# The softmaxes' exponentials divided by their sums on ScalarE, head by head, in place of one product of VectorE

**Trace summary.** One profiled execution on the slowest core, in us unless ns is written; L12 is line 12 of the kernel. 1 busy time (PEld: TensorE's weight loads), 2 busy tenths in 40 slices (PEclk: granted clock), 3 DMA queues, 4 the chain that ended last, 5 costly groups with the idle time before them and its releaser, 6 DMA issues. The chain is left out here.

```text
span 3604.8 us, 73779 instructions
## 1 busy us (share of the span) xinstructions
PE 3125.4 (87%) x21419; PEld 2248.9 (62%) x21419; DVE 2834.2 (79%) x13532; ACT 2171.8 (60%) x5256; POOL 2374.8 (66%) x2411
## 2 busy tenths in 40 slices
PE   4645789999999999999999999999999999999763
PEld 3533566666666666666666666666666666666542
DVE  5747678888888888889888888888888888895323
ACT  1003566677677767667667666776677767666410
POOL 1034777777777777777777777777777777777203
PEclk9998899999999999999999999999999999999855
DMA  4111444444444444444444444444444544455212
GB/s 125 44 29 52 126 125 130 133 133 133 131 135 133 133 137 134 135 132 135 131 135 132 134 130 133 133 133 132 134 133 133 136 132 137 133 140 141 68 28 35
DMA packets 250077, 430.78 MB, mean 120 GB/s; under 512 B 81913, under 2 KB 83108, under 8 KB 248928
## 3 DMA queue, kind: packets, MB, share of 16 engines
q1 hardware_dynamic: 181088, 289.10, 27.0%
q0 software_dynamic: 68608, 137.08, 16.4%
HBM read 421.15 MB, written 5.24 MB: 118 GB/s over the span
## 5 line engine op out<-in xcount | busy, mean ns | idle before, releaser
L647 POOL DMA_INDIRECT mem<-in_kv_table,row_now x2048 | 2201.2, 1075 | 675.8 <-issue 598.6
L1720 PE MATMUL psD<-mem,weight 128*128 128x128 f32 x8192 | 1131.7, 283 | 23.7 <-ACT kv_tok L1402 20.5
L1720 PEld LDWEIGHTS psD<-mem,weight 128*128 128x128 f32 x8192 | 1033.5, 194 | 168.2 <-issue 59.8
L1382 ACT ACTIVATE weight<-psF 128x512 f32<-128x512 f32 x1024 | 618.5, 604 | 585.0 <-PE psF L1714 582.0
L1712 PE MATMUL psF<-mem,pick 128*128 128x512 bf16 x3072 | 835.4, 381 | 0.0
L1311 ACT ACTIVATE mem<-mem,w_now 128x128 f32<-128x128 f32 x1024 | 354.9, 403 | 126.9 <-DMA mem<-in_kv_table,row_now 88.9
L1714 PE MATMUL psF<-mem,forbid_b 128*128 128x512 bf16 x1024 | 390.6, 381 | 37.7 <-ACT mem L1375 37.7
L1712 PEld LDWEIGHTS psF<-mem,pick 128*128 128x128 bf16 x3072 | 301.2, 99 | 136.3 <-issue 3.5
L1375 ACT ACTIVATE mem<-psH,lowest 128x512 bf16<-128x512 f32 x512 | 352.5, 688 | 0.0
L1375 ACT ACTIVATE mem<-psA,lowest 128x512 bf16<-128x512 f32 x512 | 351.9, 687 | 0.7 <-PE psA L1703 0.7
L975 DVE TENSOR_TENSOR mem<-mem 128x1024 f32<-128x1024 f32 (+2 forms) x384 | 297.3, 774 | 7.4 <-ACT mem L1311 5.2
(11 more groups left out here) (398 smaller groups left out, 5544.0 us busy)
## 6 DMA issues: line engine op xcount, KB each, us to landing
mem<-in_kv_dense SPq DMA_DIRECT2D x1024, 256.0 KB
mem<-in_kv_table,row_now POOLq DMA_INDIRECT x2048
mem<-in_L_tok_leaf_ids SPq DMA_DIRECT2D x4, 2048.0 KB, 10.6
mem<-in_L_tok_op_ids SPq DMA_DIRECT2D x4, 896.0 KB, 9.8
slots_x<-hid SPq DMA_DIRECT2D x4, 320.0 KB, 4.0
ex_in<-slots_x SPq DMA_DIRECT2D x8, 160.0 KB, 2.9
slots_y<-mem SPq DMA_DIRECT2D x8, 160.0 KB, 2.2
mem<-in_L_ffn_w SPq DMA_DIRECT2D x16, 64.0 KB, 2.1
```

The source lines that it names most:

```text
L647: pool.indirect_dma_start(out=got[:, h, k, :], out_offset=None, in_=t["kv_table"], in_offset=bass.IndirectOffsetOnAxis(ap=row_now[:, q, c: ...
L1382: A.activation(weight[:, a % RING, :], score_banks[a % 2], ACT.Exp).then_inc(weighed, 1)
L1720: mm = T.matmul(psD[:, head(h)], weight[:, a % RING, head(h)], table[:, a % SLOTS_T, h, :], start=(a == 0 and h == 0), stop=(a == TILES - ...
```

**Starting point.**

| what | before |
|---|---|
| time, median of 3 runs | 3605.17 us (3604.35 to 3608.16) |
| the profiled execution | 3606.6 us, its span 3604.8 us |
| TensorE matmuls, busy | 3125.4 us (87%) |
| TensorE weight loads, busy | 2248.9 us (62%) |
| VectorE, busy | 2834.2 us (79%) |
| ScalarE, busy | 2171.8 us (60%) |
| GpSimd, busy | 2374.8 us (66%) |
| granted clock of TensorE, mean | 0.956 |
| TensorE matmuls in 40 slices, tenths | 4645789999999999999999999999999999999763 |
| VectorE in 40 slices, tenths | 5747678888888888889888888888888888895323 |
| ScalarE in 40 slices, tenths | 1003566677677767667667766776677767666410 |

**Reference program.**

```python
def _L0_attn_ref(v, WQ, WK, WV, Wout, bout):
    ...
    scores = jnp.einsum('bshc,bthc->bsth', q, k) * SCALE
    A = jax.nn.softmax(scores, axis=2)
    u = jnp.einsum('bsth,bthc->bshc', A, val).reshape(B, S, H * C)
    return u @ Wout + bout

def _L0_ffn_ref(x, Wq_pk, pk_keys, Wq, keys_table, values_table, Wo):
    ...
    q = (x @ Wq).reshape(b, n, HEADS, DIM) * DIM ** (-0.5)
    kv_scores, indices = _pk(x, Wq_pk, pk_keys)
    ...
    k = jnp.einsum('bnhk,bnhkd->bnhd', kv_scores, keys_table[ind])
    v = jnp.einsum('bnhk,bnhkd->bnhd', kv_scores, values_table[ind])
    sim = jnp.einsum('bihd,bjhd->bhij', q, k)
    ...
    attn = jax.nn.softmax(sim, axis=-1)
    out = jnp.einsum('bhij,bjhd->bhid', attn, v)
    ...
    return out @ Wo
...
    h = h + _L0_attn_ref(_layernorm(h, axis=-1), ...)
    h = h + _L0_ffn_ref(_layernorm(h, axis=-1), ...)
    h = h + _L1_attn_ref(_layernorm(h, axis=-1), ...)
    h = h + _L1_ffn_ref(_layernorm(h, axis=-1), ...)
```

**Modification.** The reciprocal of the sums stays on VectorE. The product with it goes to ScalarE, as eight activations of 128x128, each with its head's reciprocal as scale. They are issued at turn 7 (`SCALE`) in the first softmax and at turn 13 (`SCALE1`) in the second, the turns that the product had on VectorE. In `pre`, ScalarE's copy of `val`, which has turn 5, now stands behind them.

```diff
--- before.py
+++ after.py
@@ -385,6 +385,7 @@
         dve_pre = sem("dve_pre")
         hn_ready, hnT_psum, hnT_ready = sem("hn_ready"), sem("hnT_psum"), sem("hnT_ready")
         qT_psum, qT_ready, val_psum, val_ready = sem("qT_psum"), sem("qT_ready"), sem("val_psum"), sem("val_ready")
+        z_ready, z1_ready = sem("z_ready"), sem("z1_ready")
         s_psum, s_shifted, s_exp, p_ready = sem("s_psum"), sem("s_shifted"), sem("s_exp"), sem("p_ready")
         pT_psum, pT_ready, att_psum = sem("pT_psum"), sem("pT_ready"), sem("att_psum")
         x_ready, xT_psum, xT_ready, sim_psum = sem("x_ready"), sem("xT_psum"), sem("xT_ready"), sem("sim_psum")
@@ -849,11 +850,10 @@
                 yield from st.step(V.tensor_reduce(bias[:, :], src, AX.X, ALU.max))
                 V.tensor_scalar(bias[:, :], bias[:, :], -scale, None, ALU.mult).then_inc(done, 1)
 
-            def softmax_scale(st, soft, buf, done):
+            def softmax_scale(soft, done):
 
                 zs = soft[1]
-                yield from st.step(V.reciprocal(zs[:, :], zs[:, :]))
-                V.tensor_tensor(buf, buf, cast_cols(zs[:, :], P), ALU.mult).then_inc(done, 1)
+                V.reciprocal(zs[:, :], zs[:, :]).then_inc(done, 1)
 
             def pairs(st, dst, l0, l1):
 
@@ -989,7 +989,7 @@
                 yield from softmax_bias(st, soft_pre, by_head, SCALE0, s_shifted)
                 yield SCALE
                 dve.wait_ge(s_exp, n)
-                yield from softmax_scale(st, soft_pre, prob[:, :, :], p_ready)
+                softmax_scale(soft_pre, z_ready)
                 yield EMBED
                 dve.wait_ge(att_psum, n)
                 yield from st.step(V.tensor_tensor(att[:, :], psB[:, 0:D], bout, ALU.add))
@@ -1078,7 +1078,7 @@
                 yield from softmax_bias(st, soft_tail, by_head, 1.0, s1_shifted)
                 yield SCALE1
                 dve.wait_ge(s1_exp, n)
-                yield from softmax_scale(st, soft_tail, prob1[:, :, :], p1_ready)
+                softmax_scale(soft_tail, z1_ready)
                 yield LN1
                 hb = hid[:, bass.ds(b * D, D)]
                 dve.wait_ge(att1_psum, n)
@@ -1300,6 +1300,12 @@
                                      accum_out=soft[1][:, h:h + 1])
                 i.then_inc(done, 1)
 
+            def softmax_scale(dst, soft, done):
+
+                for h in range(H):
+                    i = A.activation(dst[:, h, :], dst[:, h, :], ACT.Copy, scale=soft[1][:, h:h + 1])
+                i.then_inc(done, 1)
+
             def scale_rows(b):
 
                 for g, turn in zip(SCALED, SCALES):
@@ -1325,6 +1331,9 @@
                     act.wait_ge(lists_done, b)
                 act.wait_ge(s_shifted, n)
                 softmax_exp(prob, by_head, soft_pre, SCALE0, s_exp)
+                yield SCALE
+                act.wait_ge(z_ready, n)
+                softmax_scale(prob, soft_pre, p_ready)
                 yield VAL
                 act.wait_ge(val_psum, n)
                 copy(val[:, :], psE[:, :], val_ready)
@@ -1418,6 +1427,9 @@
                 yield PEAK1
                 act.wait_ge(s1_shifted, n)
                 softmax_exp(prob1, by_head, soft_tail, 1.0, s1_exp)
+                yield SCALE1
+                act.wait_ge(z1_ready, n)
+                softmax_scale(prob1, soft_tail, p1_ready)
                 yield P1T
                 act.wait_ge(p1T_psum, n)
                 copy(prob1T[:, :, :], by_head, p1T_ready)
```

**Forecast.** TensorE's in-order queue was taken to bound the batch loop: added waits of 3.6 and 2.8 us, 6.4 us a batch over 32 batches, 205 us, gave 3810 us, lowered to 3800 us for shrinking VectorE waits; range 3755 to 3835 us.

**After the run.** The edit cost 6.3% of the run time.

| what | before | after |
|---|---|---|
| time, median of 4 runs each | 3604.76 us (3602.56 to 3608.16) | 3831.33 us (3828.88 to 3833.18) |
| span of the profiled execution | 3604.8 us | 3831.4 us |
| TensorE matmuls, busy | 3125.4 us (87%) | 3205.9 us (84%) |
| VectorE, busy | 2834.2 us (79%) | 2759.7 us (72%) |
| ScalarE, busy | 2171.8 us (60%) | 2327.2 us (61%) |

The ratio is 1.0627, with a 95% interval of 1.0609 to 1.0646: the change makes the kernel slower by 226.6 us.

What follows compares the result with a forecast made beforehand.

Steps and rivals of the forecast that it cites:

- The direction: Whole kernel: slower, at 3800 us; chances were slower 0.95, the same 0.02, faster 0.03.
- the engine that sets the pace: Batch loop: TensorE, busy in nine tenths or more of nearly every slice, with an in-order queue.
- VectorE's relief: Batch loop: two VectorE products of 1.23 us leave each batch; as load this is worth little.
- The prediction's rival: Batch loop: VectorE's queue, 79% busy, sets the pace; 2.5 us a batch go, about 3530 us; faster had chance 0.03.
- a few tenths a batch: TensorE's other waits for VectorE: may shrink by this much with 2.5 us less on VectorE and a longer batch.
- The added wait: Ahead of the transposes: 3.6 us later in the first softmax, 2.8 us in the second, 6.4 us a batch.
- The clock: Behind TensorE's waits: the prediction had no term for it and took the work there as unchanged.
- The number of batches: Batch loop: 6.4 us a batch counted over 32 batches, 205 us.
- the predicted 205 us, trimmed to 195: Batch loop: 6.4 us over 32 batches gave 3810 us, taken as 3800 us for TensorE's other waits shrinking.

**Why the prediction was right, and which terms were off.**

**The main cause.** In both softmaxes TensorE waits for the divided exponentials, and its matmuls of the next tile come only behind the transposes. The change put eight ScalarE activations, 2.43 us and behind other entries of ScalarE's queue, where VectorE had one product of 1.23 us, and so made both waits longer: from 2.5 to 4.9 us a batch in the second softmax, and from none in the matmul queue (0.43 us in that of the weight loads) to 2.8 us in the first, together 5.1 us. Behind most of these waits the granted clock is at 0.50 (it was so from 2118 to 2120 us, with TensorE busy throughout), which costs another 2.9 us a batch. The two make 8.0 us, which the measured period shows: 95.6 us before, 103.6 us after. Over the loop's 28 full periods that is 224 us; the last three periods, without a first softmax, added 4.4 us, the start-up was 2.2 us shorter, and the measured loss is 226.6 us. The split is shown by a run and not only argued: with TensorE kept busy by useless transposes in the two waits, and nothing else changed, the kernel took 3746.85 us instead of 3831.33; its period was 100.7 us, and the real transposes took 1.09 us again instead of 1.9. So some 84 us of the loss depend on the clock, and the rest, some 140 us, is the longer chain.

**The direction and the engine that sets the pace were right.** The prediction said that TensorE's queue sets the pace and that what enters its waits isn't given back. With only the first softmax moved the kernel took 3734.54 us, with only the second 3708.60 us, that is 126.4 and 100.4 us more than before, which together are the whole change. The explanation by ScalarE's extra load fell: sixteen more activations a batch, spread over ScalarE's list with VectorE's products kept, gave 3606.86 us beside 3607.55 us.

**That VectorE's relief is worth little was right.** The prediction's rival was that VectorE's queue sets the pace, so that 2.5 us a batch go and the time ends at about 3530 us. VectorE's busy time did fall by 74.5 us (2834.2 to 2759.7), but the kernel became slower, and VectorE only waited longer. Ahead of the attention's bias add it waited for TensorE 87.5 us in 21 batches before, 4.2 us each, and 186.9 us in 19 batches after, 9.8 us each. The rows of VectorE's waits, first before, then after:

```profile
DVE att L995 <- PE psB L1632: 87.5, 21, 4.2
```

```profile
DVE att L995 <- PE psB L1644: 186.9, 19, 11.3
```

The prediction also said that TensorE doesn't otherwise wait for VectorE, and yet took a few tenths a batch off the sum for such waits. The trace of before has them:

```profile
PE psE L1830 <- DVE oh L1166: 31.9, 21, 1.9
PE psE L1807 <- DVE hk L703: 16.2, 21, 0.8
```

That is 2.3 us a batch, nearly as much as the second softmax's wait, but nothing came back from them: the longer, for the expert's one-hot (`oh`), was 1.5 us a batch before and 1.7 us after, the other 0.8 and 0.9 us.

**The added wait was too large in the sum.** It was put at 3.6 + 2.8 = 6.4 us a batch and measured 5.1 us. Eight activations in a row took 2.43 us and not 2.7, which had been scaled up from a row of three (1.00 us). Each lasts 0.39 us, but from the first start to the last are 2.04 us, so each further one adds only 0.29 us:

```profile
L1306 ACT ACTIVATE prob<-prob,zs_pre x8: 387/388/393, 2114.4 to 2116.4; 128x128 f32<-128x128 f32 x8
```

The first of the eight starts before the activation ahead of it has ended: at 2114.36 us, where that one lasted until 2114.46. The transposes start 0.05 us after the last division ends, not 0.2 us. And in the first softmax the tile's exponential ahead of the divisions ended 0.4 us after TensorE had run out of work, where the prediction had 0.7 us. The Trainium skill, page "ScalarE: Activation LUTs", section "What ACT_TABLE_LOAD costs", says that activations in a row overlap by about 93 ns and gives 186 ns plus 0.833 ns an element, and about 93 ns more for a scale that comes as a column of 128 values. An estimate from that page is 386 ns for one and 293 ns for each that follows, 2.4 us for eight, and the trace agrees with 2.43 and 2.46 us.

**The clock was missing.** The prediction put the clock at nothing: it took a wait as its own length and the work behind it as unchanged, although the profile of before held the sign: the median transpose behind the 2.5 us wait took 418 ns there against 273 ns for the same transposes in the first softmax, where there was no such wait. The missing term is 2.9 us a batch.

**The number of batches was too large.** The sum multiplied by 32. Only 28 of the 31 periods between the second softmaxes carry both softmaxes on TensorE's full list; the last three grew by 4.4 us together, and the start-up before the second softmax's first batch didn't grow.

So the predicted 205 us, trimmed to 195, came close to the 226.6 us by luck: errors of opposite sign cancelled. 5.1 instead of 6.4 us and 28 instead of 32 periods take 61 us off the sum, the clock adds 80 and the two ends of the loop 2. With the waits sized right and no clock term the sum would have been about 3749 us, below the stated range of 3755 to 3835 us, and the run that took the added clock loss away measured 3746.85 us. The measured 3831.33 us lies inside that range by 4 us.

**What to carry to other kernels.**

Moving work from a busy engine to a freer one doesn't help where the work is a link in a chain that the pace-setting engine waits for: compare the link's length on both engines and its place in the new engine's queue, not the busy shares. Here 1.23 us on VectorE became 2.4 us on ScalarE, behind other entries of its queue.

A wait of TensorE costs more than its length once it makes the clock fall, so read the durations and the granted clock right behind a wait in the profile of before; here 5.1 us of wait brought 2.9 us of slower work. Count the loop's full periods, not all its batches.

**What the runs showed of the hardware.**

Useless work made the kernel faster. 44 transposes of the identity a batch in TensorE's waits took 84.5 us off the changed kernel, and 12 a batch took 7.2 us off the kernel before. With them in the waits the time at half clock fell from 228.7 to 44.4 us and from 54.6 to 17.1 us.

The clock effect isn't the same in every batch. In the kernel before, the 3.3 us right behind the wait ahead of the second softmax's transposes had a granted clock of 0.51 in one batch and 1.00 in the next, and of 0.50 and 1.00 in the two after them:

```profile
2022.30:2025.60 3.30, 3.23 (x16) 0.51 0.23 60
2118.60:2121.90 3.30, 3.15 (x24) 1.00 0.33 63
```

In the kernel after, behind waits of 2.80 us ahead of the first softmax's transposes, one batch kept the full clock and the next didn't:

```profile
1910.60:1914.60 4.00, 3.94 (x31) 1.00 0.34 107
2014.00:2018.00 4.00, 4.00 (x19) 0.57 0.19 53
```

The loss also depends on more than the one wait's length: with only the first softmax moved, the second softmax's transposes behind their 2.57 us wait ran at 273 ns in the median, though in the kernel before they took 418 ns behind a wait of 2.53 us. Why the clock fell in the one and not in the other wasn't tested.
